# A vision tower with routed experts on one Trainium2 core: patch products of two image groups, memsets, row sums and per-tile counts moved

### What is the reference?

```python
h = conv(x, W) + b + pos                    # patches: 768 x 192
h = concat([cls_tok, h], axis=1)            # 26 tokens an image
h = h + attn(layernorm(h))                  # causal, 12 heads of 16
z = layernorm(h)
x2 = z + attention(rms_norm(z, w1))         # rope, causal, 12 on 3 heads of 64
h = h + x2 + moe_ffn(rms_norm(x2, w2))      # 16 experts, top 2
```

### Which lines change?

- Patches: group 2's products go to phase `a5` of round 1 (one tile ahead of each group's transposes, in place of 4 and 12 fillers), group 3's to `b4` of group 0 (in place of 14). They use bank 3 of the set, and their embedding is added by VectorE in `a5` of group 1 and `b4` of group 0. Group 2 gets a buffer of its own for the sum. The loads of tiles 4 and 5 move ahead by a group's values, those of 6 and 7 behind expert weights.
- Row sums and reciprocals of stage A go from `a4` to `a5`, so that on VectorE both groups of round 1 are subtracted first, and in rounds 2 and 3 the attended copy of `b5` comes ahead of them.
- The value copies of groups 2 and 3 are halved: two images stay in `a3`, two go behind the exponential of the B that leads.
- The memsets for B3: most go to `a4` of group 3 in four pieces; the last 192 of the 2496 columns and the probabilities' gaps stay in `b1`, behind the second normalisation.
- `u_ready[1]` counts tiles instead of groups, and TensorE turns each tile when it is there.

```diff
+        h2 = sb("hidden2", [128, GT, D])
...
+            if g == 2:
+                w.h = h2[:, :, :]
...
-                sp.wait_ge(u_ready[1], g + 1)
+                sp.wait_ge(u_ready[1], g * GT + GT)
...
                 sp.wait_ge(v_done, g + 1)
                 if g == 0:
+                    load_x(4)
+                    load_x(5)
                     continue
-                if g < 3:
-                    load_x(2 * g + 2)
-                    load_x(2 * g + 3)
...
                     sp.dma_start(big[:, GU0 + a:GU0 + a + w], wgu[:, a:a + w]).then_inc(early_in, 16)
+                if g == 1:
+                    load_x(6)
+                    load_x(7)
...
+            begin = _F["wpatch"][0]
+            ends = (_F["wqkv1"][0], _F["wproj"][0], begin + G * GT * CT * 2)
+            late_pads = [front[:, a:b] for a, b in zip((begin,) + ends[:2], ends)]
...
+            def a4(g):
+                if g == 3:
+                    pool.wait_ge(patch_done, TILES)
+                    pool.memset(B[3].ot2a, 0.0)
+                    pool.memset(B[3].ot2b, 0.0)
+                    pool.memset(late_pads[0], 0.0)
+                    pool.wait_ge(q_done, GROUPS)
+                    pool.memset(late_pads[1], 0.0)
...
-                    pool.wait_ge(patch_done, TILES)
                     pool.wait_ge(proj_done, GROUPS)
-                    pool.wait_ge(u_ready[0], GROUPS)
-                    pads(B[g])
+                    pool.wait_ge(z_ready[1], GROUPS)
+                    pool.memset(B[g].p2[:, :, :, :, S:32], 0.0)
+                    pool.memset(late_pads[2], 0.0).then_inc(pads_set, 1)
...
-                spread_values(lambda to, src: act.activation(to, src, ACT.Copy), w, range(IPT), v_a)
+                copy_values(w, (0, 1))
+                if g < 2:
+                    copy_values(w, (2, 3))
...
                 act.activation(w.sc[0:104, :], w.sc[0:104, :], ACT.Exp, scale=HD2 ** -0.5).then_inc(exp_ready[1], 1)
+                if g < 2:
+                    copy_values(A[g + 2], (2, 3))
...
                 last.then_inc(sub_ready[n], 1)
+
+            def row_sums(g, n, w, rows):
+                s3 = w.s3
                 dve.wait_ge(exp_ready[n], g + 1)
...
+            def embed(g):
+                w = A[g]
+                dve.wait_ge(patch_done, g * GT + GT)
+                bank = w.ps[3 if g >= 2 else 0]
+                dve.tensor_tensor(w.h, bank[:, 0:GT * D].rearrange("p (t n) -> p t n", t=GT),
+                                  base[:, :].unsqueeze(1).to_broadcast([128, GT, D]), ALU.add).then_inc(h_ready, 1)
...
+            def a5(g):
+                w = A[g]
+                if g == 1:
+                    embed(2)
+                row_sums(g, 0, w, 128)
...
                 softmax(g, 1, w, 104)
+                row_sums(g, 1, w, 104)
...
+                if g == 0:
+                    embed(3)
                 dve.wait_ge(pt2_done, g * 2 + 2)
...
-                    last = dve.scalar_tensor_tensor(w.u[:, t, :], w.zB[:, t, :], rs[1][:, t:t + 1], w2row,
-                                                    ALU.mult, ALU.mult)
-                last.then_inc(u_ready[1], 1)
+                    dve.scalar_tensor_tensor(w.u[:, t, :], w.zB[:, t, :], rs[1][:, t:t + 1], w2row,
+                                             ALU.mult, ALU.mult).then_inc(u_ready[1], 1)
...
+            def patch(g, t):
+                n = g * GT + t
+                bank = A[g].ps[3 if g >= 2 else 0]
+                if g >= 2:
+                    pe.wait_ge(q_ready, g * 2)
+                pe.wait_ge(x_in[n % 4], (n // 4 + 1) * 16)
...
             def a1(g):
+                if g < 2:
+                    for t in range(GT):
+                        patch(g, t)
...
-                keep_busy(w.ps[3], (4, 12, 0, 0)[g])
+                if g < 2:
+                    patch(2, g)
+                if g in (1, 2):
+                    pe.wait_ge(h_ready, g + 2)
                 pe.wait_ge(exp_ready[0], g + 1)
-                pe.wait_ge(v_a, g + 1)
+                pe.wait_ge(v_a, g * 2 + 2)
...
-                keep_busy(w.ps[3], (14, 14, 4, 15)[g])
+                if g == 0:
+                    for t in range(GT):
+                        patch(3, t)
+                else:
+                    keep_busy(w.ps[3], (0, 14, 4, 15)[g])
                 pe.wait_ge(p2_ready, g + 1)
...
-                pe.wait_ge(u_ready[1], g + 1)
-                turned(w.ps[1], w.u).then_inc(mt_done, 1)
+                turned(w.ps[1], w.u, lambda t: (u_ready[1], g * GT + t + 1)).then_inc(mt_done, 1)
```

More of the change, by code:

```diff
@@ L1051, in place @@
                                   ALU.add).then_inc(idx_ready, 1)
-            stages([a1, nothing, a3, a4, nothing, a6, nothing, a8], [nothing, b2, b3, b4, b5, b6, nothing, b8],
+            stages([a1, nothing, a3, a4, a5, a6, nothing, a8], [nothing, b2, b3, b4, b5, b6, nothing, b8],
                    {1: choose, 5: place})
@@ L1119, in _, with turned @@
             mm = pe.matmul
-            def turned(bank, src):
+            def turned(bank, src, ready=None):
                 for t in range(GT):
+                    if ready:
+                        pe.wait_ge(*ready(t))
                     for c in range(2):
@@ L1136, in keep_busy @@
                     mm(bank[:, 0:96], eye, eye[:, 0:96], start=True, stop=True)
-            def a1(g):
-                w = A[g]
-                if g >= 2:
-                    pe.wait_ge(pt_ready, g * 2)
-                for t in range(GT):
-                    n = g * GT + t
-                    pe.wait_ge(x_in[n % 4], (n // 4 + 1) * 16)
-                    for k in range(PK):
-                        last = mm(w.ps[0][:, D * t:D * t + D], patches(n)[:, 128 * k:128 * k + 128], wpatch[:, k, :],
-                                  start=(k == 0), stop=(k == PK - 1))
-                    last.then_inc(patch_done, 1)
+            def patch(g, t):
[4 more added lines that the diff above has]
+                pe.wait_ge(x_in[n % 4], (n // 4 + 1) * 16)
+                for k in range(PK):
+                    last = mm(bank[:, D * t:D * t + D], patches(n)[:, 128 * k:128 * k + 128], wpatch[:, k, :],
+                              start=(k == 0), stop=(k == PK - 1))
+                last.then_inc(patch_done, 1)
+            def a1(g):
+                if g < 2:
+                    for t in range(GT):
+                        patch(g, t)
             def a2(g):
```

16 lines of the change are left out of this document (5 added, 11 removed).

### What does the profiler show before the change?

How to read it: one execution, slowest core, us unless ns; L and a number is a source line. 1 busy time by engine, 2 the same in 40 slices (tenths; PEclk the granted TensorE clock), 3 DMA queues, 4 the chain that set the end, 5 groups by cost and what they waited for, 6 DMA issues and landing times.

```text
span 317.1 us, 5262 instructions
## 1 busy us (share of the span) xinstructions
PE 260.2 (82%) x1847; PEld 217.8 (69%) x1847; DVE 139.5 (44%) x347; ACT 103.4 (33%) x280; POOL 116.8 (37%) x128
## 2 busy tenths in 40 slices
PE   0999899997799996998898995803899989999920
PEld 0888789977589895787898885703666656667710
DVE  0153655766635587348666733460012222222214
ACT  0815843016521055412301621100344434444400
POOL 6041021390021750026791056354331445676220
PEclk9999999999999999999996899855899999999985
DMA  7400992017000050000000000493226434222026
GB/s 289 192 0 8 330 423 115 0 16 284 2 15 8 0 174 26 2 21 3 0 0 2 1 3 21 102 323 126 42 55 232 166 114 151 62 77 74 27 59 215
DMA packets 15662, 29.81 MB, mean 94 GB/s; under 512 B 6068, under 2 KB 10276, under 8 KB 15380
## 3 DMA queue, kind: packets, MB, share of 16 engines
q1 hardware_dynamic: 10948, 20.43, 18.8%
q10 hardware_dynamic: 2304, 5.16, 4.6%
q0 software_dynamic: 2384, 3.86, 3.9%
HBM read 25.36 MB, written 4.09 MB: 93 GB/s over the span
## 4 chain that ended last, share of the span: by engine, by line
PE 39%; DVE 16%; issue 15%; POOL 14%; ACT 8%; DMA 7%; POOLq 0%; SPq 0%; DVEq 0%
PE bank L1265 4%; PE bank L1148 4%; POOL slots L600 4%; PE bank L1379 4%; ACT experts L688 4%; PE bank L1136 3%; PE bank L1400 3%; POOL experts L575 3%; PE bank L1324 3%; POOL front L615 2%; PE bank L1376 2%; DVE experts L851 2%; DMA front<-fw 2%; PE bank L1125 2%; DMA front<-moe_in,probs_by_key 2%
## 5 line engine op out<-in xcount | busy, mean ns | idle before, releaser
L1136 PE MATMUL bank<-constants 128*128 128x96 f32 x306 | 41.7, 298 | 14.4 <-DMA slots<-slot_contents,slot_index 14.4
L1136 PEld LDWEIGHTS bank<-constants 128*128 128x128 f32 x306 | 40.5, 214 | 15.1 <-DMA slots<-slot_contents,slot_index 14.6
L1089 DVE TENSOR_TENSOR probs_by_key<-bank,probs_by_key 128x384 f32<-128x384 f32 x19 | 10.6, 558 | 55.3 <-PE bank L1379 48.6
L615 POOL DMA_INDIRECT front<-moe_in,probs_by_key x20 | 19.1, 957 | 35.4 <-DMA front<-moe_in,probs_by_key 31.5
L1265 PE MATMUL bank<-experts,front 96*96 96x208 f32 x160 | 29.0, 339 | 0.8 <-DVE experts L946 0.8
L1265 PEld LDWEIGHTS bank<-experts,front 96*96 96x96 f32 x160 | 26.0, 163 | 3.1 <-DVE experts L946 1.2
L600 POOL DMA_INDIRECT slots<-slot_contents,slot_index x16 | 15.8, 987 | 28.8 <-DVE slot_index L1049 24.6
L946 DVE TENSOR_TENSOR experts<-bank,constants 96x416 f32<-96x416 f32 x40 | 21.0, 580 | 10.7 <-POOL experts L575 9.8
L1379 PE MATMUL bank<-experts,probs_by_key 128*128 128x384 f32 x64 | 24.9, 512 | 0.0
L621 POOL DMA_INDIRECT parts<-front,probs_by_key x19 | 18.6, 979 | 14.3 <-DVE front L1093 10.0
L575 POOL TENSOR_TENSOR experts<-experts 96x416 f32<-96x416 f32 x20 | 21.0, 1068 | 7.6 <-DVE experts L946 7.6
(11 more groups left out here) (179 smaller groups left out, 486.4 us busy)
## 6 DMA issues: line engine op xcount, KB each, us to landing
experts<-wgu SPq DMA_DIRECT2D x6, 768.0 KB, 7.0
patches<-xp SPq DMA_DIRECT2D x6, 384.0 KB, 3.8
experts<-wdn SPq DMA_DIRECT2D x1, 2304.0 KB, 14.7
experts<-wgu ACTq DMA_DIRECT2D x4, 576.0 KB, 7.6
experts<-wgu SPq DMA_DIRECT2D x4, 576.0 KB, 4.7
front<-fw SPq DMA_DIRECT2D x1, 1840.0 KB, 10.3
experts<-wdn ACTq DMA_DIRECT2D x4, 288.0 KB, 6.2
experts<-wdn SPq DMA_DIRECT2D x4, 288.0 KB, 3.0
```

The costliest lines, as they stand in the source:

```text
L615: pool.indirect_dma_start(xy[:, j * D:j * D + D], None, moe_in, bass.IndirectOffsetOnAxis(entry[:, j * 3 + 1:j * 3 + 2].bitcast(I32), 0)). ...
L1136: mm(bank[:, 0:96], eye, eye[:, 0:96], start=True, stop=True)
```

### What were the times without the change?

| What | Value |
|---|---|
| Median of 3 runs | 319.07 us (318.53 to 319.14) |
| Profiled execution, time | 319.01 us |
| Profiled execution, span from first to last instruction | 317.1 us |
| Mean granted clock of TensorE | 0.939 |
| PE busy | 260.2 us (82%) |
| DVE busy | 139.5 us (44%) |
| POOL busy | 116.8 us (37%) |
| ACT busy | 103.4 us (33%) |

### Did it help?

Change in run time: -2.6%.

The changed kernel takes **309.4 us** (median of 4 runs, 309.0 to 310.1); the kernel before, run beside it, took 318.8 us (316.4 to 319.1). The ratio is 0.974, with a 95% interval of 0.969 to 0.978. The forecast was 309.7 us, in a range of 307.8 to 313.3. The profiled execution took 309.0 us, with a span of 307.1 against 317.1.

The account below looks back on a forecast made before the run. Chains of waits among TensorE, VectorE, ScalarE and GpSimd in four rounds set when the serial tail starts. Terms -2.65 (rounds 1 and 2), -2.95, -3.45, -0.3 sum to -9.35: 319.01 becomes 309.7 us, range 307.8 to 313.3.

Parts of the forecast that it names:

- Round 1: A0 beside A1: added patch products and embedding delay the second transposes; +0.3 us, bounds -0.1 to +0.6.
- Rounds 2 and 3: B0 beside A2, then B1 beside A3: earlier scores, exponentials and projections; -2.65 us including the first round, then -2.95.
- VectorE's masked keys cannot start before that last sum lets the port go: Second round: A2's masked keys must wait for GpSimd's last rope sum, so end only 0.3 us earlier, at 72.65.
- as only eight of the sixteen value copies (2.0 us) now lie in front, the exponential starts at 74.4: Second round, ScalarE: halving A2's value copies brings B0's exponential forward from 76.14, a gain of 1.75 us.
- Round 3's memsets: Third round: GpSimd clears B3's buffers beside VectorE's work; price taken as 0, between 0 and +3.3 us.
- Round 4: B2 beside B3: short normalisations, no long wait, clock staying at 1.00; attended copy 3.45 us earlier, bounds 1.7 to 4.2.
- Tail: After the rounds: tile-by-tile turning starts the fillers between B2's and B3's token transposes sooner; -0.3 us.
- The memsets that hold VectorE: Rival, third round: the second masked-key instruction waits for all four memsets; +3.3 us, 313.0 us; chance 0.15.
- VectorE as the bound in rounds 2 and 3: Rival: VectorE, not TensorE, sets these rounds, keys end no earlier, 6.45 us gained in all; 312.55 us; chance 0.09.
- The fall as before: Rival, fourth round: the granted clock falls as it did before; 1.75 us less gain, 311.4 us; chance 0.12.
- Slower by falls in rounds 2 and 3: Rival: new TensorE waits where patch products stood bring low clock for 36 us; +11.5, 321.2 us; chance 0.04.
- The price of 0.32 us for each microsecond at the low clock: Rival's loss rate, from scores of 3.08 becoming 4.51 us; 29 us of low clock would cancel the 9.35 gain.

Follow-up runs that it names:

- (7): Changed kernel with patch products and embeddings of groups 2 and 3, and the fillers, back in their old places; 311.9 us, ratio 0.976.
- (8): Changed kernel with row sums and reciprocals of groups 2 and 3 ahead of the attended copy again; 311.1 us, ratio 0.977.
- (9): Changed kernel with token transposes waiting for both tiles' normalisation again; 310.5 us, ratio 0.977.
- Experiment 10: Changed kernel with A2's and A3's masked keys waiting for the last rope sum, and GpSimd's bias addition behind the masked keys; 309.0 us, ratio 0.972.
- (5): Changed kernel with all sixteen value copies of groups 2 and 3 ahead of the exponential again; 309.3 us, ratio 0.972.
- (6): Changed kernel with three of the moved memsets ahead of A3's bias addition, to run beside the second masked-key instruction; 309.9 us, ratio 0.973.
- experiments 3 and 4: The kernel before, nothing edited, profiled twice more; 319.02 us and 316.84 us.

### Why was the prediction right?

The forecast was 0.3 us off, and each of its five terms within 0.35 us of what was measured. That the sum came so near is in part luck: neither the later start (0.68) nor the shorter tail (1.53) was in it, and they have opposite signs. Three of its reasons were wrong besides.

**Round 1** (+0.3; measured +0.41): as worked out, the second transposes wait for the embedding. Had the patches stood where they were, 0.65 us would have been saved (7).

**Rounds 2 and 3.** Right in their largest parts: the attended copy ahead of the row sums (8), the patches out of TensorE's queue (7), the tiles (9). The patches of A3 hide as forecast: they end at 78.1, the transposes wait 0.25 us for the probabilities. Two steps failed. "VectorE's masked keys cannot start before that last sum lets the port go": they started at 68.50, in the middle of the two last sums, as they had at 68.81 in the earlier trace rows, where the last sum ended at 69.43; it was the second sum that was held, the scores waited 0.39 us for it, and the exponential gained 1.33 us instead of 1.75 (76.14 against 75.49, less the start). Experiment 10 shows the price of that order, 0.63 us a round. And "as only eight of the sixteen value copies (2.0 us) now lie in front, the exponential starts at 74.4": with all sixteen in front it starts at the same moment (5). The copies were the last to end before, but by 0.6 us only, and behind them the subtraction was next. Of the 0.42 us that were lost at the exponential, 0.24 are left at the projection: from the attended product to there TensorE works without a gap, 3.03 us (81.15 to 84.18), where the forecast had 3.20 (80.05 to 83.25). That one error made up for part of the other is luck.

**Round 3's memsets** (price 0 of 0 to 3.3): right, and doubly. They ran behind the masked keys, so the pair that the rival needed never met; and when it was made to meet (6), it cost nothing. The Trainium skill ("SBUF — State Buffer", section "SBUF: two separate sides") has a VectorE instruction with two SBUF inputs blocked only by GpSimd instructions that read SBUF. The runs agree: memsets beside the masked keys left their 3.76 us as they were (6), while with additions beside them they took 3.76 instead of 2.82 (10).

**Round 4** (-3.45; measured -3.76): right in its size, wrong in its reason. The forecast had one cause, the wait of 1.19 us that goes, and took the fall of the clock to go with it, as a thing that the wait brings ("the 1.19 us wait in front of the fall is gone"). The executions of experiments 3 and 4 have the same wait and differ in the fall. By its bound and its rival, 1.7 us were the wait's and 1.75 the fall's; measured are 1.3 for the memsets' move and 2.5 for a fall that the profiled execution of the kernel before had and another did not. That the changed kernel is without it may be the move's doing, but is not shown to be. Against an execution without it, 316.84 us, the terms would be 9.15 - 2.48 = 6.67, and the time 310.2; the changed kernel's runs lie between 309.0 and 310.1.

**Tail** (-0.3; measured -0.23): right (9).

**The rivals.** The memsets that hold VectorE: no (6). VectorE as the bound in rounds 2 and 3: no, though its masked keys held the sum that the scores wait for (10). In the changed kernel its second maximum of B0 waits 0.98 us for these scores (74.20), the subtraction and the exponential follow, and with the patches back in TensorE's queue all of it came 1.04 us later, counted from the second transposes of round 1 (7). The fall as before: absent in every profiled execution with moved memsets. Slower by falls in rounds 2 and 3: the clock stood at 1.00 until 187.9 us, though TensorE waited 1.01 us in front of the values' product, 0.69 in the rope products and 0.39 at the scores. The price of 0.32 us for each microsecond at the low clock was too low: the clock fell at 169.4 us only, 1.4 us into the scores' row of 4.51, so the other 3.1 us cost 1.35 (4.51 against 3.16), 0.44 for each.

**The range.** Its lower end counts 0.7 us for 22 fillers; at the difference of 4.11 and 3.5 us for 30 they make 0.45. They did not lose the low clock either: the changed kernel's 22 take 4.22 us, 3.88 before.

Undone one at a time, the parts come to 1.6 us (patches), 1.8 (row sums), 1.3 (memsets), 0.6 (tiles) and nothing (value copies), 5.3 of the 6.7 us that are not the fall's. The row sums were put back in rounds 2 and 3 only. What their move is worth in round 1 shows with the patches back (7): the second transposes start 9.10 us behind the masked keys of A1 (42.51 - 33.41), 9.34 in the kernel before (42.32 - 32.98), 0.2 us. The remaining 1.1 us or so was not divided further; parts that shorten the same chain may cover for each other when one is undone.

### What carries over to other kernels?

Before a gain is ascribed to a row at a low clock, take a second profile of the same kernel: two executions with equal rows differed by one fall and 2.5 us here, more than the edit beside it was worth. Where instructions of two engines hold each other up, as masked keys and rope sums do here, their order in time decides who is late; a semaphore that puts the one that others wait for first gave 0.63 us a round. An engine's copy that feeds the next product belongs in front of row sums that nobody waits for yet: 0.9 us a round for moving two instructions.

### What did the runs show of the hardware that was not expected?

- **A fall of TensorE's clock can be there in one execution and not in the next.** After equal rows and an equal wait of 1.18 us the clock was at 0.50 (1.2 GHz) in one execution and at 1.00 (2.4 GHz) in the other; 32 passes of the scores took 4.64 us in the one and 3.16 in the other.
- **Masked keys and additions take turns.** With two masked-key instructions (1.41 us each when alone, 2.82 / 2) and GpSimd's additions queued at the same time, each one is held for about one of the other's: the last two sums took 1.21 us more (3.31 - 2.10), the masked keys 0.94 more (3.76 - 2.82), the bias addition 1.21 more (2.21 - 1.00). Neither engine's trace shows it as a wait; it stands in the length of the instruction.
- **The tail scatters by 3 us** between executions of nearly the same instructions (122.1 to 125.1 us behind the same row), as much as all that moved in round 2.
